# Score rows of two graph attention layers by transfers through memory instead of TensorE turns, setup in five banks, new orders

## What was changed

The source and target columns of `wh` are written to a small tensor in memory and read back as one 4 KB row to all 128 partitions. `target`, `peak` and `score_max` go; `z` reads the row from SBUF with a stride of two elements and takes the maximum of the source scores over 512 columns. The five weight matrices are turned into one bank each, ahead of the first `project`, and the first score vectors wait for three loads only. `ha` has one half fewer, and the scratch tile `over` goes (its step writes into `mask[1]`). The orders, stages and the bank table are new.

```diff
-    (2, "edge_gather", 0), (1, "scores", 0, 2, 1), ...
-    (1, "scores", 0, 3, 1), (1, "probs_turn", 0, 1, 0), (2, "target", 3), (2, "peak", 3), (1, "scores", 0, 1, 3),
...
 SP_ORDER = [
-    (3, "copy_adjT"), (2, "turn_adj"), (1, "load_x"), (2, "part", 0), (2, "stack", 0), (2, "part", 1), (1, "load_adj"),
-    (2, "copy_adjc"), (4, "store"), (2, "stack", 1),
+    (3, "load_adj"), (5, "score_out", 3), (5, "score_rows", 3), (3, "score_out", 0), (4, "copy_adjc"),
+    (3, "score_rows", 0), (4, "copy_adjT"), (3, "turn_adj"), (2, "load_x"), (3, "part", 0), (3, "stack", 0),
+    (3, "part", 1), (5, "store"), (3, "stack", 1),
 ]
...
+        score_parts = nc.dram_tensor("score_parts", (2, N, 2), F32, kind="Internal").ap()
+        score_rows = [sb(f"score_rows{i}", [P, N, 2], F32) for i in range(2)]
...
+                    if name == "score_out":
+                        l, = args
+                        score_rows_in[l].wait(sp, now.graph - 1)
+                        features_copied[l].wait(sp, now.graph)
+                        sp.dma_start(score_parts[half_of(l)].rearrange("(t p) c -> p t c", p=P),
+                                     wh[half_of(l)][:, :, 0:2]).then_inc(scores_out[l].sem, 16)
+                    if name == "score_rows":
+                        l, = args
+                        z_ready[l].wait(sp, now.graph - 1)
+                        scores_out[l].wait(sp, now.graph)
+                        sp.dma_start(score_rows[half_of(l)][:, :, :],
+                                     score_parts[half_of(l)].rearrange("(o n) c -> o n c", o=1).partition_broadcast(P).squeeze(1)
+                                     ).then_inc(score_rows_in[l].sem, 16)
...
                     if name == "z":
                         l, = args
-                        i, bank = half_of(l), banks[bank_of["target", l]]
+                        i = half_of(l)
+                        source_row, target_row = score_rows[i][:, :, 0], score_rows[i][:, :, 1]
                         weighed[l].wait(dve, graph - 1)
-                        peak_turned[l].wait(dve, graph)
-                        link(nc.vector.reduce_max(gmax[:, i], banks[bank_of["peak", l]][:, 0:P], AX))
+                        score_rows_in[l].wait(dve, graph)
+                        link(nc.vector.reduce_max(gmax[:, i], source_row, AX))
...
-                        target_turned[l].wait(dve, graph)
-                        nc.vector.tensor_scalar(z_lo[i][:, :], bank[:, :], gmax[:, i], 0.0, ALU.add, ALU.min)
+                        nc.vector.tensor_scalar(z_lo[i][:, :], target_row, gmax[:, i], 0.0, ALU.add, ALU.min)
...
-                    if name == "target":
-                        turn(now, step, lambda t: wh[i][:, t, 1:2].to_broadcast([P, P]), ...
-                    if name == "peak":
-                        nc.tensor.transpose(await_empty(pe, now, step)[:, 0:P],
-                                            gm[:, half_of(l)].to_broadcast([P, P]), ident[:, :]) ...
...
-            pe.wait_ge(weights_in, WEIGHT_DMAS * 16)
-            for k in range(5):
-                for c in range(DC):
-                    n = k * DC + c
-                    if n >= 2:
-                        pe.wait_ge(setup_emptied, n - 1)
-                    for r in range(DC):
-                        last = nc.tensor.transpose(banks[n % 2][:, r * P:(r + 1) * P], ...
+            def turn_weights():
+                pe.wait_ge(weights_in, WEIGHT_DMAS * 16)
+                for k in range(5):
+                    for c in range(DC):
+                        for r in range(DC):
+                            last = nc.tensor.transpose(banks[SETUP_BANKS[k]][:, c * D + r * P:c * D + (r + 1) * P], ...
...
+                    weights_turned.ahead_of(name == "project")
```

More of the change, by code:

```diff
@@ L49 @@
[L49 to L63, removed]
@@ L64 @@
-    (0, "gather", 0, 0), (0, "gather", 0, 1), (0, "gather", 0, 3), (1, "turn", 2, 1), (1, "turn", 2, 0),
-    (0, "gather", 0, 2),
+    (1, "qk", 2), (1, "qk", 3), (2, "edge_turn", 0), (2, "edge_turn", 2), (2, "edge_turn", 3), (2, "edge_turn", 1),
+    (1, "v", 1), (2, "edge_gather", 2), (2, "edge_gather", 3), (1, "scores", 0, 1, 1), (1, "scores", 0, 3, 0),
+    (1, "scores", 0, 0, 0), (1, "scores", 0, 2, 0), (2, "edge_gather", 1), (2, "edge_gather", 0), (0, "turn", 0, 1),
+    (1, "scores", 0, 0, 1), (1, "probs_turn", 0, 1, 1), (1, "probs_turn", 0, 0, 0), (1, "v", 0), (0, "turn", 0, 0),
@@ new lines @@
+    (1, "scores", 0, 2, 1), (1, "probs_turn", 0, 2, 0), (1, "scores", 0, 1, 0), (1, "probs_turn", 0, 0, 1),
+    (1, "scores", 0, 0, 2), (1, "probs_turn", 0, 3, 0), (2, "turn", 3, 1), (2, "turn", 3, 0), (0, "project", 0, 0),
+    (2, "project", 3, 0), (1, "scores", 0, 1, 2), (2, "project", 3, 1), (2, "project", 3, 3), (2, "project", 3, 2),
+    (1, "scores", 0, 3, 2), (1, "probs_turn", 0, 1, 0), (1, "scores", 1, 3, 0), (1, "scores", 0, 2, 2),
+    (1, "scores", 0, 3, 1), (1, "scores", 0, 3, 3), (1, "probs_turn", 0, 1, 2), (1, "mix", 0, 0),
@@ new lines @@
+    (1, "probs_turn", 0, 2, 1), (1, "scores", 0, 0, 3), (1, "scores", 0, 1, 3), (1, "probs_turn", 0, 3, 1),
+    (1, "probs_turn", 0, 2, 2), (1, "scores", 1, 0, 0), (0, "project", 0, 2), (1, "probs_turn", 0, 0, 2),
+    (0, "project", 0, 3), (1, "scores", 0, 2, 3), (1, "scores", 1, 1, 1), (1, "probs_turn", 0, 3, 2),
+    (1, "probs_turn", 0, 1, 3), (1, "scores", 1, 1, 0), (1, "mix", 0, 1), (1, "probs_turn", 1, 0, 0),
+    (1, "probs_turn", 0, 3, 3), (0, "project", 0, 1), (1, "scores", 1, 2, 1), (1, "probs_turn", 0, 2, 3),
@@ new lines @@
+    (1, "probs_turn", 0, 0, 3), (1, "scores", 1, 0, 1), (1, "scores", 1, 0, 3), (1, "mix", 0, 2), (1, "scores", 1, 2, 2),
+    (1, "mix", 0, 3), (1, "probs_turn", 1, 2, 1), (1, "probs_turn", 1, 1, 0), (1, "scores", 1, 2, 0),
+    (1, "scores", 1, 3, 1), (1, "scores", 1, 1, 2), (1, "probs_turn", 1, 0, 1), (2, "gather", 3, 0),
+    (1, "probs_turn", 1, 1, 1), (2, "gather", 3, 2), (1, "scores", 1, 0, 2), (1, "scores", 1, 2, 3),
+    (1, "probs_turn", 1, 2, 0), (1, "probs_turn", 1, 3, 0), (2, "gather", 3, 3), (1, "scores", 1, 3, 2),
@@ new lines @@
+    (1, "probs_turn", 1, 3, 1), (1, "scores", 1, 1, 3), (1, "mix", 1, 0), (1, "probs_turn", 1, 0, 3),
+    (1, "scores", 1, 3, 3), (1, "probs_turn", 1, 0, 2), (1, "mix", 1, 1), (1, "probs_turn", 1, 1, 2),
+    (1, "probs_turn", 1, 3, 2), (1, "probs_turn", 1, 2, 2), (1, "probs_turn", 1, 1, 3), (1, "spread", 0),
+    (1, "probs_turn", 1, 2, 3), (1, "probs_turn", 1, 3, 3), (1, "mix", 1, 2), (1, "spread", 1), (1, "mix", 1, 3),
+    (2, "gather", 3, 1), (1, "output", 1), (1, "output", 0), (0, "gather", 0, 0), (0, "gather", 0, 1),
@@ L66 @@
+    (0, "gather", 0, 3), (1, "turn", 2, 0), (1, "turn", 2, 1), (0, "gather", 0, 2), (1, "edge", 3), (1, "census"),
+    (1, "edge", 1), (1, "edge", 2), (1, "edge", 0), (0, "turn", 1, 1), (0, "turn", 1, 0), (1, "edge_rest"), (0, "qk", 0),
+    (0, "qk", 1),
 ]
 DVE_ORDER = [
-    (3, "score_max", 3), (2, "rowmax", 0, 3, 1), (3, "z", 3), (2, "rowmax", 0, 0, 3), (2, "rowmax", 0, 3, 3),
-    (2, "probs_move", 0, 3, 1), (2, "rowmax", 1, 1, 0), (2, "rowmax", 0, 1, 3), (2, "probs_move", 0, 3, 2),
-    (3, "weigh", 3, 0), (3, "weigh", 3, 3), (3, "adj_apply", 3, 0), (2, "rowmax", 0, 2, 3), (3, "weigh", 3, 2),
@@ L72 @@
[L72 to L81, removed]
@@ new lines @@
+    (3, "invert", 0), (3, "rowmax", 1, 3, 3), (3, "probs_move", 1, 3, 2), (2, "adj_apply", 0, 2), (3, "invert", 1),
+    (3, "probs_move", 1, 3, 3), (2, "weigh", 0, 3), (3, "divide", 0), (2, "weigh", 0, 0), (3, "divide", 1),
+    (2, "adj_apply", 0, 3), (2, "weigh", 0, 1), (4, "result", 1), (2, "adj_apply", 0, 0), (2, "adj_apply", 0, 1),
+    (3, "output_add", 1), (3, "stats", 2, 3), (3, "stats", 2, 2), (3, "output_add", 0), (3, "stats", 2, 1),
+    (3, "stats", 2, 0), (3, "moments", 2), (2, "elu_scale", 0), (2, "elu_scale", 1), (3, "edge_mask"),
@@ new lines @@
+    (2, "elu_merge", 0), (2, "elu_scale", 3), (2, "elu_add", 0), (2, "stats", 1, 1), (2, "elu_scale", 2),
+    (2, "stats", 1, 0), (2, "elu_merge", 1), (2, "elu_add", 1), (2, "stats", 1, 3), (2, "stats", 1, 2), (2, "moments", 1),
+    (3, "edge_take", 1), (3, "count_types"), (3, "edge_take", 2), (3, "edge_take", 3), (1, "stats", 0, 3),
+    (3, "edge_take", 0), (3, "edge_rest"), (3, "edge_max", 1), (3, "edge_max", 0), (3, "edge_slope", 1),
+    (3, "edge_max", 2), (3, "edge_max", 3), (3, "edge_neg"), (3, "edge_slope", 0), (2, "lo", 0), (3, "edge_slope", 3),
@@ new lines @@
+    (3, "edge_slope", 2), (2, "lo", 1), (2, "masks"), (1, "stats", 0, 0), (2, "lo", 3), (1, "stats", 0, 1),
+    (3, "edge_copy_even", 0), (3, "edge_copy_even", 2), (1, "stats", 0, 2), (1, "moments", 0), (2, "lo", 2),
+    (3, "edge_invert"), (2, "values", 1), (3, "edge_add", 2), (3, "stats", 3, 2), (3, "edge_add", 3), (3, "stats", 3, 3),
+    (2, "rowmax", 0, 1, 1), (2, "rowmax", 0, 3, 0), (2, "rowmax", 0, 2, 0), (3, "edge_add", 1), (2, "rowmax", 0, 0, 0),
```

(172 more changed lines are left out.)

80 lines of the change are left out of this document (14 added, 66 removed), and 16 rows, old and new, of the table BANK_TABLE.

## What the kernel has to compute

```python
Wh = h @ W                                # [512, 256]
f_i, f_j = Wh @ a1, Wh @ a2               # one source and one target score a node
e = leaky_relu(f_i[:, None] + f_j[None, :])
alpha = softmax(where(adj > 0, e, -1e9))
out = elu(alpha @ Wh)                     # layer 0; layer 3 has no elu
# layer 1: 8-head attention masked by adj; layer 2: edge attention with four type vectors
```

## Baseline

| | before |
|---|---|
| time, median of 3 | 3002.12 us (2998.23 to 3002.91) |
| the profiled execution's own time | 3001.66 us |
| its span, mean granted clock | 2999.9 us, 0.987 |
| busy: PE, DVE, ACT, POOL | 2829.9, 2343.8, 2271.9, 349.1 us |
| in 1000 to 1090 us: PE, DVE, ACT, POOL busy | 87.34, 72.93, 70.92, 10.88 us, granted clock 1.00 |
| first 100 us: PE busy | 56.42 us (3.42 + 11.44 + 9.56 + 14.35 + 17.65) |
| last 80 us (2920 to 3000): PE busy | 43.64 us |

### One profiled run, no edit

How to read it: one execution, slowest core, us unless ns; L and a number is a source line. 1 busy time by engine, 2 the same in 40 slices (tenths; PEclk the granted TensorE clock), 3 DMA queues, 4 the chain that set the end, 5 groups by cost and what they waited for, 6 DMA issues and landing times. The chain is left out here.

```text
span 2999.9 us, 65689 instructions
## 1 busy us (share of the span) xinstructions
PE 2829.9 (94%) x21620; PEld 2160.5 (72%) x21620; DVE 2343.8 (78%) x6234; ACT 2271.9 (76%) x5250; POOL 349.1 (12%) x362
## 2 busy tenths in 40 slices
PE   5899999999999999999999999999999999999985
PEld 3677777777777777777777777777777787777764
DVE  3687788888778888778888778888778888778873
ACT  2788777888777888777888777888777888777872
POOL 1011110111110111110111110111110111110100
PEclk8999999999999999999999999999999999999997
DMA  2223221222221222221222221222221222221210
GB/s 74 71 72 85 72 85 40 68 77 84 70 84 38 66 77 84 70 84 38 66 77 84 70 84 38 66 77 84 70 84 39 66 77 84 70 84 41 58 64 8
DMA packets 223949, 204.74 MB, mean 68 GB/s; under 512 B 82304, under 2 KB 199296, under 8 KB 223872
## 3 DMA queue, kind: packets, MB, share of 16 engines
q1 hardware_dynamic: 221664, 201.66, 22.7%
q10 hardware_dynamic: 2208, 2.10, 0.2%
HBM read 103.03 MB, written 50.33 MB: 51 GB/s over the span
## 5 line engine op out<-in xcount | busy, mean ns | idle before, releaser
L831 ACT ACTIVATE row_scores<-row_scores,rowmin 128x512 f32<-128x512 f32 x1024 | 736.6, 729 | 34.0 <-DVE rowmin L1041 33.6
L1041 DVE CUSTOM_DVE_ANT_0 row_scores<-bank,mask 128x512 f32<-128x512 f32 x1024 | 674.6, 686 | 58.5 <-PE bank L1191 19.3
L1185 PE MATMUL bank<-ident,row_scores 128*128 128x128 f32 x4096 | 552.2, 275 | 4.8 <-DVE z_hi L968 2.8
L1185 PEld LDWEIGHTS bank<-ident,row_scores 128*128 128x128 f32 x4096 | 470.3, 141 | 89.2 <-issue 30.6
L840 ACT COPY attend_probs<-bank 128x512 f32<-128x512 f32 x768 | 420.0, 588 | 8.3 <-PE bank L1185 4.5
L718 POOL TENSOR_TENSOR rstd<-veps,minus_half 128x4 f32<-128x4 f32 x128 | 130.2, 1017 | 2518.3 <-DVE veps L952 2518.3
L1191 PE MATMUL bank<-ks,qs 96*128 96x512 f16 x1024 | 340.7, 382 | 7.1 <-DMA ks<-head_parts 4.0
L779 ACT ACTIVATE hs<-xs,norm_bias,rstd 128x256 f32<-128x256 f32 x384 | 199.0, 591 | 178.3 <-POOL norm_bias L721 178.3
L1279 PE MATMUL bank<-attend_probs,values 128*32 128x128 f32 x8192 | 268.2, 276 | 0.0
L1191 PE MATMUL bank<-wh,back_probs 128*128 128x257 f32 x1024 | 251.1, 389 | 9.9 <-DVE back_probs L984 9.9
L1191 PE MATMUL bank<-w_scored,hT 128*128 128x258 f32 x1024 | 251.5, 389 | 2.8 <-ACT hT L790 1.3
(11 more groups left out here) (105 smaller groups left out, 4544.6 us busy)
## 6 DMA issues: line engine op xcount, KB each, us to landing
adj_in<-in_adj SPq DMA_DIRECT2D x32, 1024.0 KB, 6.8
qs<-head_parts SPq DMA_DIRECT2D x192, 128.0 KB, 3.0
ks<-head_parts SPq DMA_DIRECT2D x192, 128.0 KB, 2.8
x_new<-in_x SPq DMA_DIRECT2D x32, 512.0 KB, 3.8
head_parts<-hi SPq DMA_DIRECT2D x64, 256.0 KB, 2.1
head_parts<-lo SPq DMA_DIRECT2D x64, 256.0 KB, 2.4
adjc<-adjc SPq DMA_DIRECT2D x32, 512.0 KB, 7.4
adjT<-adjT SPq DMA_DIRECT2D x32, 512.0 KB, 2.8
```

The costliest lines, as they stand in the source:

```text
L831: nc.scalar.activation(row_scores[:, slot], row_scores[:, slot], ACT.Exp, scale=-1.0, bias=rowmin[:, gr, n:n + 1], accum_out=row_den[:, gr ...
L1041: nc.vector.tensor_tensor_reduce(out=row_scores[:, slot_of(gr, hh, t)], in0=banks[bank_of["scores", gr, hh, t]][:, :], in1=mask[0][:, t], ...
L1185: last = nc.tensor.transpose(bank[:, t * P:(t + 1) * P], src(t), ident[:, :])
```

## A guess before measuring

The prediction took TensorE to bound the loop. From 3002 us it took 54 for the turns, added 6 for bare trips at the ends and took 4 for the earlier start: 2950 us, between 2925 and 2985.

## Measured

Change in run time: +2.0%.

| | before | after |
|---|---|---|
| time, median of 4 | 3000.18 us (2997.66 to 3002.91) | 3058.23 us (3057.65 to 3062.38) |
| ratio after / before | | 1.0201, 95% interval 1.0186 to 1.0216 |
| the profiled execution's span, mean granted clock | 2999.9 us, 0.987 | 3060.6 us, 0.982 |
| TensorE busy, matmuls | 2829.9 us, 21620 | 2830.6 us, 21300 |
| first census turn to last, 31 passes | 2786.0 us, 89.87 a pass | 2846.9 us, 91.84 a pass |

The census turn is one matmul a graph (`over_one`), so it marks the passes. The kernel became 58 us slower, and all of it lies in the 31 passes between: 2.0 us more a pass, with 10 matmuls fewer. The two ends stayed as long as they were.

A forecast was written before the change was run, and what follows sets the result against it.

The forecast's parts named there:

- TensorE bounds the loop: Steady loop: TensorE is busy 87.3 of 90.0 us, so work taken from it shortens a pass almost one for one.
- the 54 us that the prediction counted: Whole kernel: removing each graph's eight target and two peak turns saves about 54 us, counting 30 full passes.
- The price of the turns: TensorE in each graph: eight target turns and two peak turns together take 1.82 us.
- The trip is hidden in the loop: Steady loop: projections stand 41 of 120 places, about 30 us, ahead of the gather, which hides the round trip.
- The trip's length: Score rows written to memory and read back: 5 us, or somewhat more with pieces of 8 bytes.
- The ends: First and last graph: bare trips cost some 3 us each beyond the replaced turns; earlier first weights give 4 us back.
- The waits that the prediction left as they were: TensorE in the loop: waits for hs, hT and ha stay about 2.6 us a pass, give or take 1 us.
- The way to slower that the prediction named: ScalarE stands at the exponentials, freeing TensorE's banks late: 1.4 us per trip, two a graph, 3034 us; slower 0.08.

## Afterwards

### Why the prediction was wrong

It said 2950 us (2925 to 2985), faster with a chance of 0.87. Measured were 3058 us against 3000. The main cause is a wait: in every pass ScalarE stands until layer 3's scores are back from their round trip through memory. With both transfers still running and nobody waiting for them (VectorE read a constant row in place of the scores), the kernel took 3002.8 us. The ten TensorE turns a pass that the trip replaces gave almost nothing back for it.

**"TensorE bounds the loop, so work taken from it shortens a pass almost one for one": this step failed.** With the ten turns taken out of the old kernel and nothing put in, the time went from 2998.6 to 2995.6 us (ratio 0.9992, interval 0.9982 to 1.0001), not down by the 54 us that the prediction counted. In over half of each pass ScalarE has no gap: it is busy for 47.90 of 48.00 us in the kernel before. The turns stand in that stretch, and TensorE only waits longer without them. The average over a pass, 87.3 us for TensorE and 71 us for ScalarE, was read as an order of the engines; it mixes this stretch with others in which ScalarE stands for several microseconds. Taking 2.2 us of ScalarE's copying away in those 48 us of the old kernel gave only 10 us (2989.7 us), so ScalarE does not set the stretch alone either. With that copying away, removing the same turns gave another 14 us, 10.7 of them in the 31 passes, where they had been worth 1.1: they count only where ScalarE has room.

**The price of the turns, 1.82 us a graph, was also too high.** It was busy time. From one matmul's start to the next the eight target turns took 1.04 us and the two peak turns 0.22 us, 1.26 us a pass.

**"The trip is hidden in the loop": this step failed too, and it is the main cause of the slowdown.** The slack was measured from the projections to the gather on TensorE, about 30 us. The first steps that need the rows are VectorE's `z` and ScalarE's exponentials. In one pass ScalarE came to them 8.7 us behind the last feature copy, while the trip took 8.0 us and `z` another 1.7 us, so ScalarE stood 1.16 us in the stretch in which it has no room. This recurs in every pass for layer 3 (32.6 us in 31 passes, 1.05 us in the mean) and not for layer 0. By the run in which nobody waits, the wait is worth 55 of the 58 us, 44 of them in the 31 passes between the ends. ScalarE's stands at the exponentials are 32.6 of these 44 us. Another 8.2 us are its waits for TensorE ahead of the copies of turned probabilities, which fell from 37.8 to 29.7 us in the 31 passes when nobody waited for the trip. The added traffic still ran there, so it is not the main cause.

**The trip's length, 5 us, was mis-sized: 8.0 us.** It came from transfers of 256 and 128 KB, whose rows say 2.1 and 2.8 us; writing 4 KB in pieces of 8 bytes took 4.1 us and spreading a row over 128 partitions 3.9 us. The Trainium skill, "DMA: Bandwidth & Descriptors", section "Why small descriptors are slow (HBM only)", puts a fixed overhead on every packet; the trace agrees in direction, with 4.1 us for 4 KB against 2.1 us for 256 KB, though no run here changed the size of the pieces.

**The ends: the sum held, the terms did not.** Forecast were 6 us lost and 4 us given back. ScalarE's bare wait for the scores grew from 2.7 to 9.7 us in the first graph and from 2.8 to 9.8 us in the last, 7 us each. One matmul a graph, the census turn, marks the passes: the time ahead of the first stayed at 142 us and that behind the last at 72 us, so other parts of the ends became shorter by as much. The early setup and the new orders are the likely ones; no run separated them. In the run in which nobody waits for the trip the two ends were 5.6 and 8.5 us shorter than in the changed kernel.

**The waits that the prediction left as they were did stay.** TensorE's waits for `hs`, `hT` and `ha` took 26.5 us in 900 us of the steady loop before and 24.2 us after. The rows cited for them cover the whole span with its ends and sum to 105 us, so the 2.6 us a pass is right for the steady loop alone.

**The way to slower that the prediction named is the mechanism that happened.** It had ScalarE standing at the exponentials until the trip ends, at 1.4 us for each of two trips a graph, 3034 us. Layer 3's trip alone stood there, 1.05 us in the mean. The chance of 0.08 was far too small because ScalarE was believed to have room.

Moving the exponentials behind the next two steps of their lists took that wait away (0.06 us) and still made the kernel slower, 3077 us: ScalarE then stood 0.93 us in every pass, and in the pass that was read another 0.71 us, for products of TensorE that were not ready, and TensorE's granted clock fell to 0.50 for a stretch of 13 of the 31 passes. How a better order would hide the trip stays open. So does the rest in the passes: without the wait the 31 passes are still 16.5 us longer than before, which the new orders or the traffic must hold between them and no run separated. Ten of these 16.5 us stand in the first three passes and the last; a steady pass takes 90.15 us against 89.93 before.

### What to carry to other kernels

Before counting a saving on the engine with the highest share, look at the stretch in which that work stands and ask which other engine has no gap there; take the work out without its replacement to learn what it is worth. When data take a longer way, measure the slack to the first step in the ordered list of any engine that waits for them, not to the engine believed to be the limit. In a level pipeline a wait that is taken away at one place comes back at the next step that isn't ready.

### What the runs showed of the hardware

- A busy share of 100% can hide waits. Turns of 128 columns last 275 ns by the rows and start 114 ns apart. TensorE showed 48.00 of 48.00 us busy in the kernel before, though with ten turns fewer its passes were hardly shorter (31 passes took 2784.9 us and not 2786.0).
- A transfer of 4 KB from 128 partitions in pieces of 8 bytes took 4.1 us (2.9 to 5.6), longer than one of 512 KB that reads one row for all partitions (3.9 us).
- VectorE's add and clamp over 512 columns took 743 ns from PSUM and 478 to 481 ns from SBUF at a stride of two elements, so these two steps of `z` take less time than before.
- TensorE's granted clock can fall inside a steady loop. In the changed kernel the granted clock was 1.00 in the first 30 passes. With the exponentials moved by two steps it was 0.50 for 3.4 us or more in 13 of 31 passes; in one of them TensorE had been busy for 1.76 of the 3.40 us ahead. With them moved by five steps it was 0.50 for 6.8 us or more in every pass.
